# Decoder layer: attention matmuls regrouped on TensorE

## The diff under test

Self scores: where a tile had one matmul for the keys before the diagonal block and one for that block, one matmul now takes all keys. Cross scores of tile 0: the mask is written first, by one matmul for each of the two banks (the mask repeated for four heads), and the scores of the heads are accumulated on it; before, each head's scores were followed by a mask matmul of their own. Cross values: the loop over the two column groups of a unit is now inside the loop over the four blocks of O.

```diff
--- before.py
+++ after.py
@@ -424,11 +424,8 @@
                     pe.wait_ge(p_ready, at(b, UNITS, u - 1))
                 for hh in range(2):
                     r = 64 * (p % 2) + 32 * hh
-                    q = qT[r:r + 32, p // 2, t * P:width]
-                    if t > 0:
-                        mm(S[u % 2][:, hh, 0:t * P], lhsT=q, rhs=kT[r:r + 32, p // 2, 0:t * P], start=True, stop=True)
-
-                    mm(S[u % 2][:, hh, t * P:width], lhsT=q, rhs=kT[r:r + 32, p // 2, t * P:width], start=True, stop=False)
+                    mm(S[u % 2][:, hh, 0:width], lhsT=qT[r:r + 32, p // 2, t * P:width],
+                       rhs=kT[r:r + 32, p // 2, 0:width], start=True, stop=False)
                 for hh in range(2):
                     last = mm(S[u % 2][:, hh, t * P:width], lhsT=identh[:, :], rhs=maskh[:, :], start=False, stop=True)
                 last.then_inc(s_done, 1)
@@ -532,6 +529,10 @@
                     pe.wait_ge(k2_ready, at(b, 1, 1))
                 if v >= 2:
                     pe.wait_ge(p_ready, at(b, UNITS, SELF_UNITS + v - 1))
+                if t == 0:
+                    for hh in range(2):
+                        mm(S[v % 2][:, hh, 0:CC * LKV].rearrange("p (c k) -> p c k", c=CC), lhsT=identb[:, :],
+                           rhs=maskb[:, :].unsqueeze(1).to_broadcast([P, CC, LKV]), start=True, stop=False)
                 for c in range(CC):
                     if v == 0:
                         pe.wait_ge(q2_ready, at(b, CC, max(2, c + 1)))
@@ -540,10 +541,7 @@
                     for hh in range(2):
                         r = 64 * g + 32 * hh
                         last = mm(S[v % 2][:, hh, c * LKV:(c + 1) * LKV], lhsT=qT[r:r + 32, c, t * P:(t + 1) * P],
-                                  rhs=k2T[r:r + 32, c, :], start=True, stop=(t > 0))
-                        if t == 0:
-                            last = mm(S[v % 2][:, hh, c * LKV:(c + 1) * LKV], lhsT=identb[:, :], rhs=maskb[:, :],
-                                      start=False, stop=True)
+                                  rhs=k2T[r:r + 32, c, :], start=(t > 0), stop=(t > 0 or c == CC - 1))
                 last.then_inc(s_done, 1)
 
             def cross_turn(b, v):
@@ -564,10 +562,11 @@
                 u = SELF_UNITS + v
                 if g == 0:
                     pe.wait_ge(attn_ready, at(b, 8, TT + v // 2))
-                for hh in range(2):
-                    pe.wait_ge(pt_ready, at(b, 2 * UNITS, 2 * u + hh + 1))
-                    r = 64 * g + 32 * hh
-                    for c in range(CC):
+                for c in range(CC):
+                    for hh in range(2):
+                        if c == 0:
+                            pe.wait_ge(pt_ready, at(b, 2 * UNITS, 2 * u + hh + 1))
+                        r = 64 * g + 32 * hh
                         h = 4 * c + 2 * g + hh
                         last = mm(O[r:r + HD, c * P:(c + 1) * P], lhsT=v2[0:LKV, h * HD:(h + 1) * HD],
                                   rhs=pT[0:LKV, v % 2, hh, c * P:(c + 1) * P], start=True, stop=True)
```

## The program it belongs to

```python
# self: 16 heads of 32, q and k rotated
scores = einsum('bhqd,bhkd->bhqk', q, k) * SCALE + add_mask      # -10000 above the diagonal
out = einsum('bhqk,bhkd->bhqd', softmax(scores), v)
# cross: kv is the context of 120 rows
scores = einsum('bhqd,bhkd->bhqk', qh, kh) * scale
mask = arange(Lkv)[None, :] <= arange(Lq)[:, None]               # binds only for the first 120 queries
out = einsum('bhqk,bhkd->bhqd', softmax(where(mask, scores, -inf)), vh)
```

## The kernel as it stood

| what | before |
|---|---|
| median time | 3560.83 us |
| profiled execution, span | 3558.2 us |
| TensorE busy | 3347.2 us (94%) |
| VectorE busy | 2786.2 us (78%) |
| ScalarE busy | 1076.4 us (30%) |
| chain that ended last | PE 70%, DVE 17%, issue 6%, ACT 4% |
| one cross stage, 1480 to 1498 us | TensorE busy 16.75 us of 18, granted clock 0.98 |
| the same, masked units, 1498 to 1517 us | TensorE busy 19.00 us of 19, granted clock 0.76 |
| four self score records of 256 and of 384 columns | 0.71 us, 0.92 us |

### Its profile

The page is one execution under the profiler, slowest core; times in us unless marked ns, Lnnn a source line. Parts: engine busy times, 40 slices in busy tenths (PEclk is TensorE's granted clock), DMA queues, the critical chain, the costliest instruction groups (busy, mean ns, idle before and its releaser), DMA issues.

```text
span 3558.2 us, 53657 instructions
## 1 busy us (share of the span) xinstructions
PE 3347.2 (94%) x16896; PEld 2053.1 (58%) x16896; DVE 2786.2 (78%) x7335; ACT 1076.4 (30%) x3401; POOL 1332.3 (37%) x1189
## 2 busy tenths in 40 slices
PE   8999999999899999999999998999989999899995
PEld 5774467744676446764477544775457744577432
DVE  2339888798877988779886897869888698886975
ACT  3541045311552015420164102641025410344111
POOL 3004642146322563126521265213643046430564
PEclk9999999999999999999999999989999999999998
DMA  3115632256223553236522374214743157331654
GB/s 124 36 38 182 229 122 96 70 195 223 92 94 103 195 197 90 82 113 213 191 86 74 128 259 153 76 70 157 261 136 98 43 182 250 115 118 41 197 169 122
DMA packets 204337, 482.35 MB, mean 136 GB/s; under 512 B 87953, under 2 KB 89361, under 8 KB 201969
## 3 DMA queue, kind: packets, MB, share of 16 engines
q0 software_dynamic: 150016, 281.21, 25.6%
q1 hardware_dynamic: 54000, 197.29, 15.5%
HBM read 734.14 MB, written 8.39 MB: 209 GB/s over the span
## 4 chain that ended last, share of the span: by engine, by line
PE 70%; DVE 17%; issue 6%; ACT 4%; POOL 2%; DMA 1%; SPq 0%; DVEq 0%; POOLq 0%; ACTq 0%
PE T L603 12%; PE S L614 11%; PE M L373 8%; PE M L603 6%; PE O L603 6%; DVE y L1064 5%; DVE rowsG L1017 4%; PE O L460 4%; PE T L445 4%; PE O L572 3%; PE S L542 2%; PE S L429 2%; PE T L558 2%; PE T L512 2%; PE S L431 1%
## 5 line engine op out<-in xcount | busy, mean ns | idle before, releaser
L1207 POOL DMA_INDIRECT rowsG<-table_dram,idx x1024 | 1131.5, 1105 | 1422.9 <-DVE y L1064 966.5
L1017 DVE CUSTOM_DVE_ANT_0 rowsG<-rowsG,x 128x512 f32<-128x512 f32 x1024 | 742.9, 767 | 82.5 <-DMA rowsG<-table_dram,idx 51.9
L1064 DVE SCALAR_TENSOR_TENSOR y<-rowsG,gvalid,y 128x512 f32<-128x512 f32 x944 | 718.6, 761 | 24.1
L714 ACT ACTIVATE pT<-T 128x512 f32<-128x512 f32 (+4 forms) x704 | 307.6, 486 | 587.0 <-PE T L445 246.7
L614 PE MATMUL S<-ring,qT 128*128 128x512 f32 x1024 | 461.8, 594 | 11.2 <-DVE qT L1103 11.0
L603 PE MATMUL T<-actT,ring 128*128 128x512 f32 x1024 | 450.7, 593 | 0.0
L614 PEld LDWEIGHTS S<-ring,qT 128*128 128x128 f32 x1024 | 193.4, 190 | 261.4 <-issue 236.3
L603 PEld LDWEIGHTS T<-actT,ring 128*128 128x128 f32 x1024 | 194.3, 190 | 241.7 <-issue 240.7
L897 DVE TENSOR_REDUCE nmax<-S 128x2 f32<-128x256 f32 (+3 forms) x256 | 209.8, 822 | 109.6 <-PE S L433 104.6
L745 ACT ACTIVATE vp<-S,nmax 128x512 f32<-128x512 f32 (+3 forms) x512 | 265.8, 530 | 96.9 <-DVE nmax L897 95.1
L1214 POOL DMA_DIRECT2D out_dram<-y x32 | 18.9, 594 | 651.9 <-DVE y L943 649.3
(11 more groups left out here) (156 smaller groups left out, 4783.8 us busy)
## 6 DMA issues: line engine op xcount, KB each, us to landing
ring<-pieces_dram SPq DMA_DIRECT2D x336, 512.0 KB, 4.7
rowsG<-table_dram,idx POOLq DMA_INDIRECT x1024, 4.7
xT<-x_feat_dram SPq DMA_DIRECT2D x8, 1024.0 KB, 8.6
xres<-x_tok_dram SPq DMA_DIRECT2D x8, 1024.0 KB, 11.6
out_dram<-y POOLq DMA_DIRECT2D x32, 256.0 KB, 3.4
ctxT<-ctx_feat_dram SPq DMA_DIRECT2D x8, 240.0 KB, 12.2
bo_all<-rows_dram SPq DMA_DIRECT2D x2, 256.0 KB, 5.7
cos<-consts_dram SPq DMA_DIRECT2D x1, 256.0 KB, 5.2
```

The source lines that it names most:

```text
L714: return nc.scalar.activation(dst, src, ACT.Identity, bias=bias, scale=scale)
L1017: return v.tensor_tensor_reduce(out=rowsG[:, g % SLOTS, 0:D], in0=rowsG[:, g % SLOTS, 0:D], in1=x2[:, t, :], scale=1.0, scalar=0.0, op0=AL ...
L1064: ins = v.scalar_tensor_tensor(out=y3[:, t, :], in0=rowsG[:, g % SLOTS, D:EROW], scalar=gvalid[:, t, e:e + 1], in1=base, op0=ALU.mult, op1 ...
L1207: g.indirect_dma_start(out=rowsG[:, n % SLOTS, :], out_offset=None, in_=table, in_offset=bass.IndirectOffsetOnAxis(ap=idx[:, t, e:e + 1], ...
```

## Expected

TensorE was taken to set the time in the attention stages, where it is nearly always busy. Savings of 38 + 22 + 11 + 15 = 86 us gave 3475 us, range 3435 to 3515.

## Measured

The kernel now needs 2.5% less time.

| what | before | after |
|---|---|---|
| median time | 3559.58 us | 3469.92 us |
| ratio | | 0.9747, 95% interval 0.9731 to 0.9764 |
| profiled execution, span | 3558.2 us | 3471.5 us |

A forecast was written before the change was run, and what follows sets the result against it.

The forecast's parts named there:

- terms for the mask (38 us): Cross scores: masked unit shrinks from 5.02 to about 1.7 us, 53 us of TensorE over 16 units, 38 us counted.
- for the clock (15 us): Masked stretch, granted clock 0.76: shorter, denser stretches may keep the clock up, 15 us added.
- cross values term (22 us): Cross values: records fall from 0.116 to 0.073 us, 44 us less TensorE, 22 us counted because of waits for ScalarE.
- self scores term (11 us): Self scores: merged 512-column pair saves 0.12 us in each of 192 units, 23 us, half counted: 11 us.
- The other side: TensorE waits in every unit, clock falls in cross and normalisation stages, 8 batches lose about 10 us each: 3575 us; slower 0.02.

## Review

### Why the prediction was right in its total and wrong in its terms

The main cause of the 89.7 us is the mask of the cross scores. Before, each head's narrow score matmul was followed by a mask matmul on the whole array. With that mask regrouped alone the kernel took 3489.56 us, 70.3 us less.

**The terms for the mask (38 us) and for the clock (15 us) were together 17 us too small, and the clock's was the mis-sized one.** The forecast let a masked unit shrink from 5.02 to 1.7 us, counted 53 us of TensorE for it, and let 38 of them through as time. But 5.02 us held half clock already: where the clock stayed full, a masked unit with the old mask took 4.43 us. The runs separate the two effects. In the kernel before, the part of a sequence from its second masked unit to its last cross values takes 19.5 us at a granted clock of 0.82, 18.1 at 0.91 and 16.5 at 1.00, for the same work. That prices half clock at 0.43 us per us, and the masked stretches (first masked unit to last cross values) together held 89 us of it. With the mask regrouped alone they held none, which is worth about 38 us, and the shorter units are worth about 36. The stretches shrank by 74.2 us, and 4.7 us came back outside them. So 38 us for shorter units was about right, though its working mixed the effects, and 15 us for the clock was less than half of it.

**What made the masked unit slow is the alternation of two array shapes.** The forecast said that eight wide mask matmuls sit between the narrow ones, and did not tell their number from their place. With just as many narrow mask matmuls placed ahead of the scores, the kernel took 3486.53 us, as fast as with one wide matmul per bank. A head took 0.57 us when its scores and its mask alternated with the next head's; two heads took 0.62 us together once their scores stood side by side. The Trainium skill, "TensorEngine Tiling (Array Packing)", section "Key Properties", says that a change of tiling mode drains TensorE. The trace agrees, with 0.57 us for one head against 0.62 us for two. The mask also adds to what the scores just before it wrote, and might wait for that; no run separates the two reasons. But the work behind an unmasked unit, which adds to nothing of the scores, begins 0.22 us later, too, than the score records alone explain.

**The clock's fall in the masked units came without idle time.** In one masked unit of the kernel before, eight alternations run from 1497.7 us with TensorE busy in the records throughout; as these stretches of it show (start and end, length, busy times, then granted clock):

```profile
1497.00:1501.00 4.00, 4.00 (x28) 2.80 (x24) 1.00 (x2) 3.38 (x15) 0.00 (x0) 1.00 0.00 0
1501.00:1504.00 3.00, 3.00 (x14) 2.41 (x15) 2.01 (x4) 0.00 (x0) 0.00 (x0) 0.53 0.00 0
1504.00:1508.00 4.00, 4.00 (x21) 2.84 (x20) 3.65 (x15) 3.82 (x18) 0.00 (x0) 0.50 0.01 2
```

The clock goes from the upper level (2.4 GHz) to the lower (1.2 GHz) at about 1501, amid the masked unit. With half as many alternations (3493.6 us) it was 1.00 from the second masked unit on in all eight sequences. The Trainium skill, "TensorE: Matmul & The Clock Gate", section "What's actually happening", says that the clock is set by how busy the array has been recently; by the busy time of the records the trace does not agree, as TensorE was busy for all of the 4.00 us before the fall. The runs show that regrouping the mask ends the falls inside the masked units. They do not show that alternation always brings one: with the old mask and only the values changed, three of eight sequences ran at 1.00 from the second masked unit on, and in the one shown the clock had fallen earlier, in unmasked work. How the chip weighs the work stays open.

**The cross values term (22 us) came out near the 24.5 us measured alone, by two errors that nearly cancel.** The forecast took the cost of a record from the self values, which alternate column groups already (0.073 us against 0.116), for 44 us of TensorE, and let half of it through, since the turns waited for ScalarE in some units. The 0.116 held half clock of the masked stretches: with the mask regrouped alone the cross values fell from 118.7 to 106.9 us, in their old order. The new order alone took 33 us of TensorE (118.7 to 85.5), and about three quarters of it came through. With the whole change the cross values take 75.0 us, and TensorE's waits ahead of the cross turns rose from 36.1 to 44.7 us.

**The self scores term (11 us) was wrong.** The forecast took 0.75 us for the 384-column pair, which runs on into more work of the same shape, added 0.21 for 128 columns and compared with 0.75 + 0.33. The 0.33 contain the change to the full-array mask matmul that follows in both kernels, so it isn't saved. Measured from the scores to that mask it is 1.08 us before and 1.06 us merged, and the self merge alone took 3561.48 us against 3559.86, ratio 1.0004 (0.9995 to 1.0013): nothing.

**The other side** (waits in every unit and a lower clock) was not met: the clock's mean rose from 0.966 to 0.976. Its price did not add up either: 10 us in each of eight sequences on top of the forecast gives 3555 us, not 3575, and 3555 would still have been faster than before.

That the total came out within 6 us is in part luck: mask and clock were 17 us too small, the values 2 us too small, and the self scores 11 us too large. The three parts measured alone add to 93.2 us, 3.5 more than the whole change, which is within the intervals.

### What to carry to other kernels

Keep matmuls of one tile shape together, and let neighbours use different row or column groups: bring in masks and biases in one block ahead of the narrow scores (3489.56 us here), or at least behind two heads at a time (3493.6 us). In such a block their number matters little. Merging matmuls of the same shape that follow each other anyway moves the same columns, and here it saved nothing (3561.48 us against 3559.86). Before a stretch is priced from a timeline, look up its granted clock and price the clock's share by itself: a slow stretch may be slow for the clock (33.1 us at 0.79, 28.6 at 0.94 for the same work), and the work around it pays as well. A mean over the whole span carries that share with it.

### What the runs showed of the hardware

- TensorE's clock fell to half with TensorE busy in all of the 4.00 us before: 89 us of half clock in the masked stretches of before, none in their 181.5 us with the mask regrouped alone. Half clock cost 0.43 us per us here. Over the whole execution it fell by less, as the mean clock rose from 0.966 to 0.975 only.
- A mask matmul whose 480 columns repeat 120 columns of its source four times took as long as four separate ones: 0.51 us for two against 0.52 us for eight.
- Two heads' scores side by side took as long to the mask behind them as one head's alone: 0.41 us (1474.57 to 1474.98 with two, 1497.68 to 1498.09 with one).
- At full clock, 16 f32 records of 128 columns took 1.00 us with two column groups in turn and 1.46 us with one group after the other (120 rows). The self values, with 128 rows and the groups in turn, took 1.00 us as well (1847.53 to 1848.53).
